# First batch of an attention and expert layer: keys read in halves, rows of the maxima on two queues

## The diff under test

Batch 0's keys are read in two halves of the pairs of heads, with a semaphore each. Batch 0's rows of the maxima go out ahead of batch 2's stack reads, one half on SyncE's queue and one on ScalarE's; the load of batch 4 stands in front of them. The clears of the fourth ring buffers of `k_stack` and `v_aug` move from VectorE to GpSimd, with a semaphore of their own.

```diff
@@ -138,13 +138,15 @@
         c_in, bv_out, expert_in = sem("c_in"), sem("bv_out"), [[sem(f"expert_in{m}_{n}") for n in range(0, NE, 3)] for m in range(3)]
         q_split_set = sem("q_split_set")
         wqk_hi_set, wqk_lo_set, xT_hi_set, xT_lo_set = (sem(n) for n in ("wqk_hi_set", "wqk_lo_set", "xT_hi_set", "xT_lo_set"))
+        fourth_set = sem("fourth_set")
         k_ones, v_clear, consts_set = sem("k_ones"), sem("v_clear"), sem("consts_set")
         bqs_set = sem("bqs_set")
         q_mm, k_mm, v_mm = sem("q_mm"), sem("k_mm"), sem("v_mm")
         qk_f = sem("qk_f")
         split_step, parts_out = sem("split_step"), sem("parts_out")
         stack_in = [sem(f"stack_in{r}") for r in range(RING)]
-        first_k_out, first_q_out, first_k_in = sem("first_k_out"), sem("first_q_out"), sem("first_k_in")
+        first_k_out, first_q_out = sem("first_k_out"), sem("first_q_out")
+        first_k_in = [sem(f"first_k_in{n}") for n in range(2)]
         first_q_in = [sem(f"first_q_in{n}") for n in range(2)]
         max_in = [sem(f"max_in{r}") for r in range(RING)]
         v_set = sem("v_set")
@@ -340,9 +342,12 @@
             def first_stack(b):
 
                 sp.wait_ge(first_k_out, 16 * PARTS)
-                for u in range(2):
-                    sp.dma_start(k_stack[b.ring][HALF * u:HALF * u + ROWS, :, :],
-                                 k_parts_dram[b.ring].rearrange("(g u) d c t -> u (d c) g t", u=2)[u]).then_inc(first_k_in, 16)
+                for n in range(2):
+                    pairs = slice(n * PAIRS // 2, (n + 1) * PAIRS // 2)
+                    for u in range(2):
+                        sp.dma_start(k_stack[b.ring][HALF * u:HALF * u + ROWS, pairs, :],
+                                     k_parts_dram[b.ring].rearrange("(g u) d c t -> u (d c) g t", u=2)[u][:, pairs, :]).then_inc(first_k_in[n], 16)
+
             def k_part_out(b, part, signal):
 
                 first, count = QPART.index(part), QPART.count(part)
@@ -370,15 +375,28 @@
                 sp.wait_ge(q_split_set, 3)
                 q_part_out(b, 2, first_q_out)
 
+            def row_maxima_in(b):
+                sp.wait_ge(max_rows_set, b.count(1, 1))
+                for u in range(2 if b.c else 1):
+                    sp.dma_start(q_stack[b.ring][HALF * u + ROWS:HALF * u + ROWS + 2, :, :],
+                                 max_rows[H * u:H * u + H, :]).then_inc(max_in[b.ring], 16)
+
             def slot(t):
+                if t.neg.c == 0:
+                    sp.wait_ge(v_mm, t.load.count(1, 1 - RING))
+                    load(t.load)
+                    row_maxima_in(t.neg)
                 b = t.stack
                 if b.live and b.later(RING):
 
                     sp.wait_ge(score_mm, b.count(H, H * (1 - RING)))
                 elif b.live:
-                    sp.wait_ge(k_ones, b.c + 1)
+                    if b.c < RING - 1:
+                        sp.wait_ge(k_ones, b.c + 1)
+                    else:
+                        sp.wait_ge(fourth_set, 1)
                 b = t.load
-                if b.live and b.later(3):
+                if b.live and b.later(3) and t.neg.c:
                     if b.later(RING) and not t.stack.later(RING):
                         sp.wait_ge(v_mm, b.count(1, 1 - RING))
                     load(b)
@@ -391,12 +409,8 @@
                         for u in range(2):
                             sp.dma_start(stack[b.ring][HALF * u:HALF * u + ROWS, :, :],
                                          dram[b.ring].rearrange("(g u) d c t -> u (d c) g t", u=2)[u]).then_inc(stack_in[b.ring], 16)
-                b = t.neg
-                if b.live:
-                    sp.wait_ge(max_rows_set, b.count(1, 1))
-                    for u in range(2):
-                        sp.dma_start(q_stack[b.ring][HALF * u + ROWS:HALF * u + ROWS + 2, :, :],
-                                     max_rows[H * u:H * u + H, :]).then_inc(max_in[b.ring], 16)
+                if t.neg.live and t.neg.c:
+                    row_maxima_in(t.neg)
                 b = t.soft
                 if b.live:
                     if b.later(2):
@@ -472,6 +486,14 @@
             columns = ident[:].rearrange("p (g w) -> p g w", w=32)
             pool.tensor_copy(used_first[:, 0:4 * W].rearrange("p (g w) -> p g w", w=W), columns[:, :, 0:W]).then_inc(consts_set, 1)
             pool.tensor_copy(used_first[:, 4 * W:P].rearrange("p (g w) -> p g w", g=4), columns[:, :, W:32]).then_inc(consts_set, 1)
+
+            r = RING - 1
+            pool.memset(k_stack[r][:].rearrange("p h t -> p (h t)").bitcast(F32), TWO_ONES).then_inc(fourth_set, 1)
+            pool.memset(v_aug[r][:], 0.0).then_inc(fourth_set, 1)
+            pool.wait_ge(fourth_set, 2)
+            for u in range(2):
+                ins = pool.memset(v_aug[r][:, :, u, :, 2 * D + u:2 * D + u + 1], 1.0)
+            ins.then_inc(fourth_set, 1)
 
             def split_x(g, r):
                 pool.wait_ge(x_hi_set, g + 1)
@@ -700,8 +722,10 @@
                             act_e.wait_ge(v_mm, b.count(1, 1))
                         if b.later(RING):
                             act_e.wait_ge(av_mm, b.count(4, 4 * (1 - RING)))
+                        elif b.c < RING - 1:
+                            act_e.wait_ge(v_clear, 2 * (b.c + 1))
                         else:
-                            act_e.wait_ge(v_clear, 2 * (b.c + 1))
+                            act_e.wait_ge(fourth_set, 3)
                         for u in range(2):
                             nc.scalar.activation(
                                 v_aug[b.ring][:, :, u, :, D * u:D * u + D],
@@ -755,6 +779,9 @@
                             for n in range(0, NE, 3):
                                 if t.soft.c == expert_slot(m, n):
                                     load_expert(m, n)
+                if t.neg.c == 0:
+                    act_e.wait_ge(max_rows_set, 1)
+                    act_e.dma_start(q_stack[0][HALF + ROWS:HALF + ROWS + 2, :, :], max_rows[H:2 * H, :]).then_inc(max_in[0], 16)
                 if t.proj.c == 2:
                     load_constants()
                 if t.proj.c == 3:
@@ -815,7 +842,7 @@
             def row_maxima_scores(b, h, i):
 
                 if i == 0 and b.c == 0 and h in (0, H // 2):
-                    pe.wait_ge(first_k_in, 32)
+                    pe.wait_ge(first_k_in[h // (H // 2)], 32)
                     pe.wait_ge(first_q_in[h // (H // 2)], 32)
                 elif i == 0 and h == 0:
                     pe.wait_ge(stack_in[b.ring], b.lap(64, 64 if b.ring else 0))
@@ -1090,10 +1117,9 @@
             dve.wait_ge(q_split_set, 2)
             nc.vector.tensor_tensor(q_split[:, 2, :], rq[:], q_split[:, 1, :], ALU.subtract).then_inc(q_split_set, 1)
             clear_values(1)
-            for r in (2, 3):
-                clear_keys(r)
-                clear_values(r)
-            dve.wait_ge(v_clear, 2 * RING)
+            clear_keys(2)
+            clear_values(2)
+            dve.wait_ge(v_clear, 2 * (RING - 1))
 
             step = [0]
 
```

## The computation

```python
qkv = (x @ W_qkv.T + b_qkv).reshape(B, T, H, 3 * hs)
q, k, v = qkv[..., :hs], qkv[..., hs:2 * hs], qkv[..., 2 * hs:]
att = jnp.einsum('bthd,bshd->bhts', q, k) / math.sqrt(hs)
att_v = jnp.einsum('bhts,bshd->bthd', jax.nn.softmax(att, axis=-1), v)
x = layernorm(x + att_v.reshape(B, T, C) @ W_out.T + b_out)
```

## The kernel as it stood

| | |
|---|---|
| time, median of 3 (lowest, highest) | 765.24 us (764.53, 765.32) |
| profiled execution: its time, its span | 764.94 us, 763.1 us |
| TensorE matmul busy | 740.5 us, 97% |
| VectorE busy | 630.9 us, 83% |
| ScalarE busy | 521.4 us, 68% |
| GpSimd busy | 500.8 us, 66% |
| mean granted TensorE clock | 0.98 |
| chain that ended last | PE 93%, DVE 2%, DMA 1%, issue 1%, ACT 1%, POOL 1% |

### Profiler output for the unedited kernel

How to read it: one execution, slowest core, us unless ns; L and a number is a source line. 1 busy time by engine, 2 the same in 40 slices (tenths; PEclk the granted TensorE clock), 3 DMA queues, 4 the chain that set the end, 5 groups by cost and what they waited for, 6 DMA issues and landing times.

```text
span 763.1 us, 20494 instructions
## 1 busy us (share of the span) xinstructions
PE 740.5 (97%) x7004; PEld 531.6 (70%) x7004; DVE 630.9 (83%) x1353; ACT 521.4 (68%) x1069; POOL 500.8 (66%) x714
## 2 busy tenths in 40 slices
PE   4899999999999999999999999999999999999996
PEld 2456665665666566566554788888888888888886
DVE  6889999999999999999997657988666766666676
ACT  3289899998988889898888646454454544455442
POOL 7356888878777787877624755566565655655564
PEclk8599999999999999999999999999999999999999
DMA  6667666675665556656611745454554544455440
GB/s 171 179 160 190 182 174 185 169 191 162 168 172 156 172 148 169 171 160 174 154 32 43 203 116 115 118 130 117 152 128 128 126 127 129 129 125 124 125 106 29
DMA packets 202369, 108.93 MB, mean 143 GB/s; under 512 B 10537, under 2 KB 202281, under 8 KB 202281
## 3 DMA queue, kind: packets, MB, share of 16 engines
q1 hardware_dynamic: 198560, 105.22, 52.9%
q10 hardware_dynamic: 3720, 2.57, 1.4%
HBM read 73.41 MB, written 33.82 MB: 141 GB/s over the span
## 4 chain that ended last, share of the span: by engine, by line
PE 93%; DVE 2%; DMA 1%; issue 1%; ACT 1%; POOL 1%; ACTq 0%; POOLq 0%; SPq 0%; DVEq 0%
PE bank L1037 17%; PE bank L841 16%; PE bank L810 11%; PE bank L848 9%; PE bank L849 9%; PE bank L850 9%; PE bank L826 8%; PE bank L934 3%; PE bank L904 3%; PE bank L958 2%; PE bank L965 1%; PE bank L990 1%; DVE negmax L1188 1%; PE bank L869 1%; PE bank L974 1%
## 5 line engine op out<-in xcount | busy, mean ns | idle before, releaser
L1188 DVE TENSOR_REDUCE negmax<-bank 128x2 f32<-128x512 f32 x512 | 322.9, 679 | 16.1 <-PE bank L826 13.7
L666 ACT ACTIVATE probs<-bank 128x512 f32<-128x512 f32 x512 | 294.2, 613 | 47.7 <-PE bank L810 43.8
L784 ACT ACTIVATE q_stack<-k_stack 128x512 f32<-128x512 f32 x128 | 80.8, 631 | 152.3 <-DVE k_stack L1247 152.1
L826 PE MATMUL bank<-k_stack,q_stack 48*128 48x256 bf16 x1024 | 163.5, 281 | 8.8 <-DMA q_stack<-q_parts_dram 6.1
L810 PE MATMUL bank<-q_stack,k_stack 50*128 50x256 bf16 x1024 | 157.7, 274 | 0.7 <-ACT probs L666 0.4
L1247 DVE TENSOR_TENSOR k_stack<-bank,probs 128x512 f32<-128x512 f32 x128 | 88.3, 689 | 71.0 <-PE bank L850 69.5
L841 PE MATMUL bank<-probs,v_aug 128*32 128x256 f32 x2048 | 137.6, 386 | 0.2 <-ACT attT L677 0.2
L848 PE MATMUL bank<-x_hi,hi_w 128*128 128x512 f32 x288 | 126.5, 439 | 1.3 <-DVE res L1200 0.5
L810 PEld LDWEIGHTS bank<-q_stack,k_stack 50*128 50x128 bf16 x1024 | 75.9, 95 | 72.2 <-issue 35.3
L849 PE MATMUL bank<-x_hi,lo_w 128*128 128x512 f32 x288 | 114.2, 396 | 0.0
L850 PE MATMUL bank<-x_lo,hi_w 128*128 128x512 f32 x288 | 113.7, 395 | 0.0
(11 more groups left out here) (132 smaller groups left out, 1198.2 us busy)
## 6 DMA issues: line engine op xcount, KB each, us to landing
probs<-route_dram SPq DMA_DIRECT2D x128, 256.0 KB, 5.0
k_stack<-k_parts_dram SPq DMA_DIRECT2D x64, 192.0 KB, 4.1
q_stack<-q_parts_dram SPq DMA_DIRECT2D x62, 192.0 KB, 3.4
q_parts_dram<-q_parts SPq DMA_DIRECT2D x32, 192.0 KB, 2.1
k_parts_dram<-k_parts SPq DMA_DIRECT2D x32, 192.0 KB, 2.2
k_parts_dram<-k_parts SPq DMA_DIRECT2D x32, 128.0 KB, 2.0
q_parts_dram<-q_parts SPq DMA_DIRECT2D x32, 128.0 KB, 2.1
x_sb<-x SPq DMA_DIRECT2D x32, 128.0 KB, 2.2
```

The source lines that it names most:

```text
L666: nc.scalar.activation(probs[h][:], score_ps[bank(b, h)][:].rearrange("p (j t) -> p j t", j=NT), ACT.Exp).then_inc(exp_done, 1)
L784: nc.scalar.activation(act[n % DEPTH], gated[n % DEPTH] if n else up1_ps[0][:], ACT.Silu).then_inc(act_set, 1)
L826: mm = pe.matmul(max_ps[bank(b, h)][:, i * T:(i + 1) * T], q_stack[b.ring][first:last, h // 2, i * P:(i + 1) * P], k_stack[b.ring][first:l ...
L1188: nc.vector.tensor_reduce(negmax[b.ring % 2][:, :, column], max_ps[bank(b, head)][:].rearrange("p (i s) -> p i s", i=NT), AX_X, ALU.max, n ...
```

## Forecast, written ahead of the run

No single engine bounds the first 40 us, where batch 0's stacks are awaited; TensorE is the limit from about 40 us. 0.3 + 0.2 = 0.5 us, so 765.24 - 0.5 = 764.7 us, range 763.2 to 765.9.

## On the chip

The kernel needs nearly the same time, 0.17% less.

| | before | after |
|---|---|---|
| time, median (lowest, highest) of 22 runs each | 765.53 us (764.19, 766.20) | 764.16 us (763.66, 764.57) |
| ratio, 95% interval | | 0.9983 (0.9977 to 0.9989) |
| profiled execution: time, span | 764.94, 763.1 us | 763.92, 762.1 us |

The kernel became faster: the medians differ by 1.37 us, and by the ratio it is 0.17% (0.11 to 0.23%). The single times of before spread over 2.0 us, those of after over 0.9 us.

The account below looks back on a forecast made before the run.

Parts of the forecast that it names:

- Halves of the keys: Batch 0's start: fewer key bytes compete with the query reads, which are not issued earlier; 0.3 us (0 to 0.8).
- Rows of the maxima on two queues: Weight load idle 0.50 us at 32.26 us: second transfer lands about 0.7 us earlier, but matmuls run to 32.24; counted 0.2.
- Batch 2's stack reads, moved back, are still in time: Reads move from about 26 to about 30 us, take 3 to 4 us to land, needed near 38 us: no loss.
- Two clears fit into GpSimd's idle time: GpSimd was idle 3.44 us ahead of 5.75 us; two clears of 0.9 us each fit in.
- VectorE's were off the path: The clears that VectorE did before the change were said to be off the path; no gain was counted.
- The strongest way to slower: GpSimd's clears beside VectorE's take twice as long, pushing batch 0's key and query splitting back 1 to 2 us, to 767.0.
- Half of the gain is lost if the clock's rise stays put: Granted clock, 0.50 between 39 and 40 us, 1.00 from 46: if its rise stays put, half the gain is lost.
- 1 to 2 us more are won if it comes a few us earlier: If the granted clock's rise comes a few us earlier, another 1 to 2 us is won.
- within 0.2%: Outcome for the whole kernel's time, chance 0.76; faster by over 0.2% had 0.16, slower by over 0.2% 0.08.

## Looking back

### Why the prediction was right in its outcome and wrong in two of its terms

**The main cause.** Two parts of the change, batch 0's keys read in halves and its rows of the maxima sent ahead of batch 2's stack reads, earn 1.37 us together and nothing that the runs resolve apart. With the keys in halves alone the kernel took 765.34 us against 765.49; with all of the change but the halves, 765.46. The halves start the row maxima of batch 0 at 14.01 us instead of 15.26. Without the rows' new place, TensorE then waits 1.76 us at its first shifted score for the rows of the maxima, which stand on SyncE's queue behind the stack reads of batch 2, and these behind a wait for batch 2's parts. With the rows in front of those reads the chain of waits reaches the shifted scores 1.28 us earlier. From there TensorE has no gap that would take it up: 1.04 us of it are left at 42 us and 1.0 at the end of the profiled pair. What else the change moved, the clears and the load of batch 4 ahead of the rows, was kept wherever this gain was measured (764.16 us, and 764.02 with both rows on one queue) and was not taken back by itself.

**Halves of the keys: 0.3 us (0 to 0.8), since the chain waits for the queries.** This is the term that was mis-sized; it measured 1.25 us at the first product. The prediction reasoned that the wait that ended last was for the queries and that halving the keys would not issue them earlier. Both are true: the whole keys of the kernel before had landed by 14.3 us, the first queries at 15.13, and their issue stayed at 10.3 us. But their landing did not stay: the chain's wait for the first half of the queries fell from 4.49 to 3.21 us. The likely reason is the one that the prediction priced too low, fewer key bytes ahead of them. Whole keys were all issued within 0.84 us; in halves, the second half goes out about 0.9 us behind the first. How the packets of the two queues are interleaved on the DMA engines was not measured, so this stays an argument. The other thing that the longer issue does is to put off batch 1's writes. Two 4-byte loads behind whole keys put them off by 0.7 us; that shortened the wait by only 0.2 to 0.3 us and, with the loads' small tile taken last, left the time at 765.25 us against 765.60. The whole keys, at 14.3 us, would have been the next limit; so it also counts that TensorE need not wait for the second half. When it was made to, it started at 15.82 us.

**Rows of the maxima on two queues: 0.2 of the 0.50 us of idle.** Wrong as a term of a sum. With the keys whole it is worth nothing that the runs resolve (765.46 us), because TensorE's own products ended at the moment when the rows came, as the prediction saw in the chain. But it was priced at the old start, with the first product at 15.26 us. At the new start, 14.01 us, the rows in their old place came 1.76 us late (measured with the halves alone). The prediction added two terms where the second was the condition of the first: for the halves alone its reasoning would have forecast 0.3 us, and the time, 765.34 against 765.49 us, did not move by more than its noise. The second queue, which the prediction priced at 0.7 us of earlier landing, was not what mattered: with both rows on one queue, but ahead of the reads, the kernel took 764.02 us. The Trainium skill, in "DMA: Bandwidth & Descriptors", section "Queues, rings and completion order", says that each DMA engine takes the descriptors of one ring in order and goes round between the rings by whole packets. The traces agree with the first half of this: the second of the two transfers of rows, 8 KB, took 3.33 us to land right behind four reads of 192 KB on its own queue, and 2.02 us in a kernel in which those reads had all been issued 2.3 us before it (keys whole, with two 4-byte loads behind them). No run bears on the second half.

**Batch 2's stack reads, moved back, are still in time.** Right for the reads themselves: issued by 31.3 us, and neither chain of the two kernels shows a wait for them. The prediction did not look at what follows them on the queue. With both rows on one queue, batch 3's reads went out at 39.67 us, in the kernel before at 37.31, and TensorE waited 0.56 us at 45.22 us for the rows of batch 1 behind them. The change itself has no such wait in its trace.

**Two clears fit into GpSimd's idle time, and VectorE's were off the path.** The first half is right: 0.95 us each, 1.47 us of idle left, and the split of the keys began at 5.79 us as against 5.75. The strongest way to slower, clears that take twice as long beside VectorE's, did not happen. The second half holds only for the old start. With the halves alone, VectorE's last clear ended at 14.86 us and stood on the chain with 0.10 us; so the move should be worth about 0.1 us at the new start; no kernel tried it apart, and no time would resolve it.

**Half of the gain is lost if the clock's rise stays put, and 1 to 2 us more are won if it comes a few us earlier.** Neither happened. The rise from a granted clock of 0.50 to 1.00 moved by 0.8 us, the work by 1.28, and 0.24 us went that way: 1.04 us are left at 42 us, and the span fell by 1.0.

**The forecast.** 764.7 us with 763.2 to 765.9, and "within 0.2%" as the likeliest, against 764.16 us and -0.17%. The size was short by more than half (0.5 against 1.37 us) for the reason above. That the time still lies in the range is owed to its width of 2.7 us and not to the sum, whose two terms are each worth about nothing alone. The likeliest outcome was hit with 0.03 percentage points to spare, with an interval that reaches from 0.11 to 0.23%: that part was luck.

### What to carry to other kernels

A wait that ends together with the engine's own work is worth nothing as things stand and can cost the whole gain once that work comes earlier. So before pricing an earlier start, move every later transfer's time of issue along with it and see which stay behind, above all those behind a wait on an in-order queue. Look, too, at what the change itself adds to such a queue. What the small, urgent transfer needed here was a place ahead of the bulk reads on its queue; a second queue was the lesser part. And when an experiment gains where its trace shows no reason, compare the stages that were not edited before believing it.

### What the hardware showed that was not expected

- In a kernel with two added loads of 4 bytes, the place where their small tile and its semaphore were declared changed the expert stage, which uses neither, from 314.0 us to 313.2 us between its first and last split, and the kernel's time from 765.25 to 764.10 us (ratios to the kernel before of 0.9997 and 0.9982). The other kernels, some of which also number their semaphores otherwise, all had 314.0 or 314.1 us, which speaks for the tiles' addresses; it wasn't tried apart.
- TensorE's clock went from 0.50 to 1.00 at 40.3 us in the trace of before, 39.5 after, 39.1 with both rows on one queue, 41.1 with the halves alone, and 42.1 in both kernels that had whole keys and two 4-byte loads behind them, though in these two the first shifted score started at 32.1 and 32.4 us, as before. The place of the rise varies by more than the work that precedes it. In the chain of before, two products of a row maximum took 0.21 us in a row at 0.50 and 0.11 at 1.00, so a microsecond at 0.50 costs half a microsecond of work, and these 3 us may carry up to 1.5 us of the 2.0 us by which the times of one kernel spread; that they do was not shown. One pair of traces fits it: the kernel with the two loads and its tile taken last has its rise 1.8 us later than before, with the same start, and a span that is 0.7 us longer (763.8 and 763.1 us).
